# Queries out of PSUM by ScalarE, first key transfers on ScalarE's queue, and the differential keys in two steps

## The chip, the cores and the metric

The kernel runs on all 8 NeuronCores of one Trainium2 chip (two dies of four cores). Each core works on its own: there is no exchange between them. The metric is the device time of one launch in microseconds, that of the slowest core. Engines: TensorE (PE), VectorE (DVE), ScalarE (ACT), GpSimd (POOL); SyncE (SP) only issues DMAs here. Each engine runs its own instructions strictly in order, and waits on semaphores.

## The reference

Input x is 4 sequences of 1024 tokens by 128 features. In short:

```python
for l in range(4):                       # post-layernorm transformer layers
    qkv = layer_norm(x) @ Wi[l].T + bi   # (project step of the layer)
    S = q @ k.T / sqrt(8) + causal + alibi     # 16 heads of 8 features
    a = softmax(S) @ v
    x = x + a @ Wo.T + bo ; h = gelu(layer_norm(x) @ F1.T + b1)
    x = x + h @ F2.T + b2
x = x0 + final_norm(x)
y = layer_norm(x); y = (silu(y@w1*s1) * (y@w2*s2)); y = gelu(y@h1*..); y = gelu(y@h2*..)
x = layer_norm(x + y@w3*s3)              # ternary stage, 512 hidden
S1, S2 = two softmaxes of one head pair  # differential attention, no mask, 8 pairs
x = x + (S1 - lambda*S2) @ v @ Wp + bp   # lambda from four small vectors
x = layer_norm(x); top-1 of 8 experts (128 -> 512 -> 128, gelu), x = layer_norm(x + gate*expert(x))
```

The norms' places are simplified above. What matters here is that every layer makes queries, keys and values of all tokens; that the queries are (psum + bias) times 8 to the -0.5; and that queries and keys are split into three bf16 parts each, whose products stand for the f32 product.

## The kernel before, in words

Two cores share a sequence. Each computes the four causal layers and the ternary stage for all 1024 tokens, then differential attention and experts for its own half. Tokens are cut in blocks of 512, 256 and 256 (BLOCK_TILES, blocks 0 to 2); a layer's work on one block outside attention is a "side". Sides 0, 1 and 2 project layer 0 for blocks 0, 1 and 2. Block 0 has its own buffers (chain 0), blocks 1 and 2 share theirs (chain 1), so that side 2 may write its parts only when side 1's have been moved.

**A side's projection.** DVE takes stats of x (L1760), moments (L1767, L1769), POOL takes the power -0.5 (`root`, L1176), DVE normalises (L1776), PE transposes (`turn2`, L1334), ACT copies out with the norm's scale and bias (`copy`, L1541), PE multiplies by the q and k weights (`project`, L1393) and the v weights (L1404). Then `q_out` (DVE, L1802) takes q out of PSUM as f32 with bias and scale, `k_out` (ACT, L1555) does k. Of each, ACT makes the first bf16 part (`part1`, L1572), POOL (DVE for side 0) the rest (`rest`, L1183 or L1826), ACT the second part (L1579), POOL or DVE the third (L1189 or L1831). SP moves each part into `q_buf` and `k_buf` by DMA (`load`, L889): part 1 goes to three row blocks, part 2 to two, part 3 to one, so 6 DMAs each for q and k, 128 KB each for block 0. The load of a part waits for both q's and k's part.

**Attention.** A "unit" is a team of 4 heads of a block. PE makes scores with queries as rows (L1251), masks them by a small matmul (L1280), DVE takes maxima (L1692, L1686), POOL splits the maximum in two bf16 (`split`, L1100, L1102), PE transposes it (L1321), DVE copies it (L1717) and SP moves it into `q_buf` (`max_rows`, L1033). PE then makes scores with keys as rows (L1264), with the maximum already taken off, ACT takes the exponential (L1590), PE multiplies by the values (L1309).

**The order.** A planner in Python (class Plan) simulates the five queues with a cost per task, a rank per task and given start times, and the order in which it starts tasks is the order in which they are written on each engine. So a change of a cost or of a start time can change the order on every queue. In it `("landed", k)` stands for the arrival of x, with start times 3.7, 6.8 and 6.8 us for the three blocks. x comes in two DMAs (tiles 0 to 3, tiles 4 to 7), in `set_up_loads`, all on SP's queue.

**The differential keys.** After the ternary stage's last product (w3, L1441), DVE adds and takes stats for a half h of the tokens (512), moments of all four tiles (L1863, L1865), POOL the root (L1193), DVE the norms (L1870), PE one transpose group (`p_turn`, L1334), ACT one copy (L1607), PE the products pk and pq (L1454) and pv (L1462), ACT `pk1` (L1628), DVE `pk_rest` (L1875), ACT `pk2` (L1633), DVE `pk3` (L1880), and SP moves the parts (`keys`, L889). The first units of differential attention use only the keys of half 0; the later units need half 1.

## Time and profile before

| | us |
|---|---|
| median of 3 runs (lowest, highest) | 818.95 (818.59, 819.09) |
| the profiled execution, its own time | 819.64 |
| its span, slowest core (core 0) | 817.8 |
| spans of the other cores | 809.2 to 814.9 |
| busy: PE, DVE, ACT, POOL | 748.0, 602.7, 552.6, 186.3 |

The span is from the first to the last instruction of a core. Times in the rows are microseconds from the start of the span of their core; busy time is a union over an engine's instructions.

### The profile page before, as it was taken

To read this page: it belongs to the slowest core of one execution; us is meant where nothing else is said; L and a number is where in the kernel's file an instruction comes from. 1 tells how busy PE (TensorE), PEld (TensorE's weight loads), DVE (VectorE), ACT (ScalarE), POOL (GpSimd) and SP (SyncE) were. 2 spreads that over 40 slices of the span, in tenths; PEclk is the share of its full clock that TensorE was granted. 3 is DMA by queue.
4 is the path that set the end of the run, shared out by engine and by line. 5 is a ranking of instruction groups with operands and counts; after the bars stand their busy time and mean duration, and the time that the engine had idled before them with its cause. 6 is when DMAs were issued, how large, how long until landed. Compare 5 with 4: busy or idle time off the path is not lost.

```text
span 817.8 us, 22431 instructions; the slowest of 8 cores (809.2 to 817.8 us)
## 1 busy us (share of the span) xinstructions
PE 748.0 (91%) x7840; PEld 424.7 (52%) x7840; DVE 602.7 (74%) x1485; ACT 552.6 (68%) x1063; POOL 186.3 (23%) x307
## 2 busy tenths in 40 slices
PE   4599999999989999999899999988999988997996
PEld 2354465565545555545555545543554433344996
DVE  3789879898987999878899888951053688991433
ACT  2247868979785888987877888794333374778552
POOL 1213123224312231513331421230010011410000
PEclk9769999999999999999999999999999998999999
DMA  5454312010100210010210020020013120000000
GB/s 109 123 149 153 96 28 79 3 45 3 45 2 9 79 36 12 14 32 9 79 45 3 6 66 3 9 80 6 1 52 109 53 60 2 2 3 1 1 7 8
DMA packets 38569, 33.19 MB, mean 41 GB/s; under 512 B 6976, under 2 KB 33600, under 8 KB 38208
## 3 DMA queue, kind: packets, MB, share of 16 engines
q1 hardware_dynamic: 38464, 31.76, 14.1%
q8 instruction: 70, 1.15, 0.6%
q14 instruction: 35, 0.29, 0.1%
HBM read 16.23 MB, written 0.26 MB: 20 GB/s over the span
## 4 chain that ended last, share of the span: by engine, by line
PE 70%; DVE 9%; issue 8%; ACT 7%; SPq 2%; DMA 2%; POOL 1%; POOLq 0%; ACTq 0%; DVEq 0%
PE psum L1309 18%; PE psum L1251 11%; PE psum L1264 9%; PE psum L1430 7%; DVE parts L1692 6%; ACT probs L1590 5%; PE psum L1363 4%; PE psum L1371 4%; PE psum L1280 3%; SPq L889 2%; PE psum L1497 2%; PE psum L1393 2%; PE psum L1506 2%; PE psum L1420 2%; PE psum L1334 2%
## 5 line engine op out<-in xcount | busy, mean ns | idle before, releaser
L1692 DVE TENSOR_REDUCE parts<-psum 128x4 f32<-128x512 f32 (+1 forms) x704 | 402.9, 619 | 66.4 <-PE psum L1251 45.7
L1590 ACT ACTIVATE probs<-psum 128x512 f32<-128x512 f32 (+1 forms) x736 | 377.2, 586 | 110.1 <-PE psum L1264 53.8
L1251 PE MATMUL psum<-k_buf,q_buf 64*128 64x512 bf16 (+3 forms) x896 | 196.4, 344 | 14.5 <-issue 3.5
L1309 PE MATMUL psum<-probs,v_aug 128*18 128x256 f32 (+3 forms) x2816 | 192.0, 387 | 12.1 <-ACT probs L1590 11.2
L1264 PE MATMUL psum<-q_buf,k_buf 64*128 64x256 bf16 (+3 forms) x1408 | 190.5, 275 | 4.8 <-DMA q_buf<-maxT 2.4
L1251 PEld LDWEIGHTS psum<-k_buf,q_buf 64*128 64x128 bf16 x896 | 61.8, 95 | 111.6 <-ACT probs L1590 33.5
L1280 PE MATMUL psum<-eye,later 64*128 64x128 bf16 (+1 forms) x1280 | 114.2, 210 | 0.0
L1309 PEld LDWEIGHTS psum<-probs,v_aug 128*18 128x18 f32 x2816 | 65.1, 97 | 77.6 <-ACT probs L1590 26.8
L1264 PEld LDWEIGHTS psum<-q_buf,k_buf 64*128 64x128 bf16 x1408 | 73.7, 95 | 54.3 <-ACT probs L1590 18.6
L1280 PEld LDWEIGHTS psum<-eye,later 64*128 64x128 bf16 x1280 | 85.5, 97 | 20.9 <-issue 2.8
L1100 POOL CAST max_bf<-neg_max 128x8 bf16<-128x8 f32 (+1 forms) x60 | 11.9, 198 | 269.7 <-DVE neg_max L1702 243.9
L1136 POOL TENSOR_TENSOR o_rec<-o_sum,minus_one 128x16 f32<-128x16 f32 (+1 forms) x15 | 53.7, 3582 | 34.7 <-DVE o_sum L1727 34.5
L1686 DVE TENSOR_REDUCE parts<-psum 128x4 f32<-128x512 f32 (+1 forms) x96 | 54.2, 594 | 6.9 <-PE psum L1280 6.5
L1662 ACT ACTIVATE k_buf<-psum,eb 128x256 f32<-128x256 f32 x64 | 26.6, 471 | 23.9 <-PE psum L1497 22.3
L1371 PE MATMUL psum<-f,hid 128*128 128x128 f32 x256 | 38.7, 298 | 2.6 <-ACT hid L1547 1.2
L1363 PE MATMUL psum<-xnT,f 128*128 128x256 f32 (+1 forms) x96 | 37.3, 489 | 0.2 <-ACT xnT L1541 0.2
L1371 PEld LDWEIGHTS psum<-f,hid 128*128 128x128 f32 x256 | 33.4, 203 | 7.7 <-DVE parts L1692 4.0
L1741 DVE TENSOR_TENSOR x<-xb,psum 128x256 f32<-128x256 f32 (+1 forms) x24 | 12.1, 505 | 27.3 <-PE psum L1371 20.4
L1176 POOL TENSOR_TENSOR rstd<-var_eps,neg_half 128x2 f32<-128x2 f32 (+1 forms) x30 | 24.2, 808 | 28.3 <-DVE var_eps L1769 24.7
L1541 ACT ACTIVATE hid<-psum,lcols 128x256 f32<-128x256 f32 (+1 forms) x48 | 25.5, 551 | 6.3 <-PE psum L1363 5.8
L1430 PE MATMUL psum<-k_buf,th 128*128 128x512 f32 x64 | 29.0, 598 | 0.3 <-ACT k_buf L1617 0.3
L1991 DVE TENSOR_TENSOR xhat<-psum,lrows 128x256 f32<-128x256 f32 x16 | 6.8, 425 | 29.3 <-PE psum L1506 24.2
(167 smaller groups left out, 794.5 us busy)
## 6 DMA issues: line engine op xcount, KB each, us to landing
k_buf<-k_part SPq DMA_DIRECT2D x36, 128.0 KB, 2.4
q_buf<-q_part SPq DMA_DIRECT2D x60, 64.0 KB, 2.0
q_buf<-q_part SPq DMA_DIRECT2D x24, 128.0 KB, 2.4
k_buf<-k_part SPq DMA_DIRECT2D x48, 64.0 KB, 2.1
f<-in_layer_f SPq DMA_DIRECT2D x8, 256.0 KB, 3.6
th<-in_tern_h SPq DMA_DIRECT2D x2, 1024.0 KB, 7.7
f<-in_moe_w SPq DMA_DIRECT2D x8, 256.0 KB, 3.4
th<-in_moe_w SPq DMA_DIRECT2D x8, 256.0 KB, 3.1
```

The lines of the kernel that those rows point to most:

```text
L1136: nc.gpsimd.tensor_tensor(o_rec[:, p, 0:nt], sums[:, :, :, HD], minus_one[:, 0:nt, :], ALU.pow).then_inc(A["o_step"], 1)
L1251: mm = nc.tensor.matmul(b[:, col:col + m], queries_of(u)[rows, pair, r * P:(r + 1) * P], k_buf[rows, u.layer % 2, pair, kb * HALF:kb * HAL ...
L1264: mm = nc.tensor.matmul(b[:, col:col + w], k_buf[rows, u.layer % 2, pair, j * P:(j + 1) * P], queries_of(u)[rows, pair, c0:u.W], start=beg ...
L1280: return nc.tensor.matmul(dst, later[rows, turned, part, :], ones, start=False, stop=ends)
L1309: mm = nc.tensor.matmul(bank(PV_BANK)[32 * h:32 * h + SUMS, c0:u.W], v_augs[u.layer % 2][:, j, u.team // 2 * TEAM + h, (HD + 1) * u.part:( ...
L1363: nc.tensor.matmul(dst[:, 0:a.W], f1[:, a.ffn, f * P:(f + 1) * P], turned_of(a), start=True, stop=True)\
L1371: mm = nc.tensor.matmul(dst[:, token_cols(t)], hids[a.chain][:, f, token_cols(t)], f2[:, a.ffn, f, :], start=f == 0, stop=f == FT - 1)
L1430: mm = nc.tensor.matmul(dst, w[:, i, f * P:(f + 1) * P], src(h)[:, i, :], start=i == 0, stop=i == FT - 1)
L1590: nc.scalar.activation(probs[:, at % PROBS, 0:u.seen(i)], b, ACT.Exp).then_inc(A["exp_done"], 1)
L1662: nc.scalar.activation(experts_hidden(b, n)[:, f, :], src, ACT.Gelu_apprx_tanh, bias=eb1[:, n, f:f + 1])\
L1686: taken = nc.vector.tensor_reduce(parts[:, r, h:h + 3:2, c:c + m // P], b[:, 0:2 * m].rearrange("p (h c k) -> p h c k", h=2, k=P), op=ALU. ...
L1692: taken = nc.vector.tensor_reduce(parts[:, r, h, c:c + m // P], b[:, col:col + m].rearrange("p (c k) -> p c k", k=P), op=ALU.max, axis=AX.X)
```

## The change

- `q_out` moves from DVE to ACT, as Identity with scale and a bias that is already scaled. POOL makes that bias once per layer (`scale_bq`, a 128x1 operation, rank 2), after the layer's weights have landed; for layer 0 that is all three transfers of QKV0 (weights, columns, rows).
- The loads of q and of k become separate tasks. Side 0's k loads are issued from ACT's queue, all after side 0's `part2` of k; its q loads and everything else stay on SP.
- `landed` start times become 3.9, 10.9, 10.9. Side 2's first parts also follow `split(0)` of the first unit.
- PE starts with 13 matmuls of zeros after two memsets (before: 4, after all 17), and does three more after side 0's transposes.
- The differential stage's moments, root, transposes, copy and keys go in quarters (256 tokens). `keys` still moves a whole half, once both quarters are there. Half 1's queries, values and own rows follow both `pk3`.
- One small Exp on ACT after the last `pk2` (`exp_table`).
- The planner's costs of transposes (0.22 per tile to 0.03 + 0.11 per tile), of masks (0.08 per bank to 0.054 per diagonal) and of loads change.

```diff
-                at = (3.7, 6.8, 6.8)[a.blk]
+                at = (3.9, 10.9, 10.9)[a.blk]
...
-            moved = [("load", a.prev.index, part) for part in range(3)] if behind2 else []
-            add("DVE", ("q_out", k), dve_cost(W) + 0.1, [("q", k)] + done, 1, signals=("added",), frees=("q", k))
+            moved = [("load", a.prev.index, x, part) for x in "qk" for part in range(3)] if behind2 else []
+            if (l, a.blk) == (0, NBLK - 1):
+                moved.append(("split", 0))
+            if a.blk == 0:
+                add("POOL", ("scale_bq", l), 0.15, late(f"weights{l}") if l else (), 2, signals=("scaled_bq",))
+            add("ACT", ("q_out", k), act_cost(W) + 0.09, [("q", k), ("scale_bq", l)] + done, 0, signals=("emptied",), frees=("q", k))
             add("ACT", ("k_out", k), act_cost(W) + 0.09, [("k", k)] + done, 0, signals=("emptied",), frees=("k", k))
...
-                add("SP", ("load", k, part), 0.55 * (2 * (3 - part) + (part == 0 and l > 0)), [(f"part{part + 1}", k, x) for x in "qk"] + exps, 1, lands=3.0)
+                for x in "qk":
+                    add("ACT" if (k, x) == (0, "k") else "SP", ("load", k, x, part), 0.63 * (3 - part + (part == 0 and l > 0 and x == "q")),
+                        [(f"part{part + 1}", k, x)] + exps + ([("part2", k, x)] if (k, x) == (0, "k") else []), 1, lands=2.4)
...
-            masked = bool(u.diagonals("score", i))
+            marks = len(u.diagonals("score", i))
...
-            add("PE", ("score", n, i), 0.012 + cols / 2400 + 0.08 * masked, needs, 9, signals=("ring_full",), takes=True,
+            add("PE", ("score", n, i), 0.012 + cols / 2400 + 0.054 * marks, needs, 9, signals=("ring_full",), takes=True,
...
-        item(("t_turn", h), 1.25, normed, ("t_copy", h, "in"), 3)
+        item(("t_turn", h), 0.47, normed, ("t_copy", h, "in"), 3)
...
+        for i in range(2):
+            mine = range(2 * i, 2 * i + 2)
+            add("DVE", ("t_moments", h, i), 0.4, [("t_stats", h, t) for t in mine], 1, signals=("t_moments",) * 2 + ("t_var",))
+            add("POOL", ("t_root", h, i), 0.7, [("t_moments", h, i)], 0, signals=("t_rstd",))
+            for t in mine:
+                add("DVE", ("t_norm", h, t), 0.28, [("t_root", h, i)], 1, signals=("t_xhat",))
+            item(("p_turn", h, i), 0.25, [("t_norm", h, t) for t in mine], ("p_copy", h, i), 1)
+            add("ACT", ("p_copy", h, i), act_cost(2 * P), [("p_turn", h, i), ("up", h, FT - 1)], 0, signals=("emptied",),
+                frees=("p_turn", h, i))
+            item(("pk", h, i), 0.44, [("p_copy", h, i)], ("pk_rest", h, i), 1)
+            add("ACT", ("pk1", h, i), act_cost(2 * P) + 0.09, [("pk", h, i)] + was + moved, 0, signals=("pk1",))
+            add("DVE", ("pk_rest", h, i), dve_cost(2 * P), [("pk1", h, i)] + was, 1, signals=("pk_rest",), frees=("pk", h, i))
+            add("ACT", ("pk2", h, i), act_cost(2 * P) + 0.04, [("pk_rest", h, i)], 0, signals=("pk2",))
+            add("DVE", ("pk3", h, i), dve_cost(2 * P), [("pk2", h, i)], 1, signals=("pk3",))
+        copied = [("p_copy", h, i) for i in range(2)]
+        last_keys = [("pk3", h, i) for i in range(2)] if h else []
...
+            add("SP", ("keys", h, part), 0.72 * (3 - part), [(after, h, i) for i in range(2)] + end, 1, lands=2.4)
+        add("DVE", ("pq_out", h), 3 * dve_cost(HALF // 2) + 0.15, [("pq", h)] + last_keys, 1, signals=("q_step",) * 3, frees=("pq", h))
...
+    add("ACT", ("exp_table",), 0.2, [("pk2", 1, i) for i in range(2)], 0, table="exp")
...
+        def move_in(e, k, x_, part):
+            a = sides[k]
+            l, name = a.project, ("part1", "part2", f"part3{int(k == 0)}")[part]
+            task = (f"part{part + 1}", k, x_)
+            if part == 0 and l > 0 and x_ == "q":
+                u = last_of[CAUSAL, l - 1, a.blk]
+                e.wait_ge(A["exp_done"], u.st0 + len(u.st))
+                e.dma_start(q_bufs[a.blk][MAX_ROW::ROW_BLOCKS], q_extra[0, 0, :, :, a.cols]).then_inc(A[f"q_loaded{a.blk}"], 16)
+            e.wait_ge(C[name], value(name, task))
+            if x_ == "q":
+                move_part(e, part, q_parts[a.chain][:, part, 0:a.W], q_bufs[a.blk], Q_PARTS, A[f"q_loaded{a.blk}"])
+            else:
+                move_part(e, part, k_parts[a.chain][:, part, 0:a.W], k_buf[:, l % 2, :, a.cols], K_PARTS, A[f"k_loaded{a.blk}"])
...
+                    sp.wait_ge(R[name], max(value(name, (name, h, i)) for i in range(2)))
...
+                def scale_bq(l):
+                    if l:
+                        weights_landed(g, l)
+                    else:
+                        g.wait_ge(S0["qkv0"], 16 * len(QKV0))
+                    nc.gpsimd.tensor_scalar(bq[:, l:l + 1], lcols[:, l, BQ:BQ + 1], SCALE, None, ALU.mult).then_inc(C["scaled_bq"], 1)
...
+                def keep_busy(n):
+                    for t in range(n):
+                        nc.tensor.matmul(bank(PV_BANK)[:, token_cols(t)], zeros[:, :], zeros[:, :], start=True, stop=True)
...
+                    if k == 0:
+                        keep_busy(3)
...
+                pe.wait_ge(S0["memset"], 2)
+                keep_busy(13)
                 pe.wait_ge(S0["memset"], MEMSETS)
-                for t in range(4):
-                    nc.tensor.matmul(bank(PV_BANK)[:, token_cols(t)], zeros[:, :], zeros[:, :], start=True, stop=True)
...
+                def q_out(k):
+                    a = sides[k]
+                    if a.projected:
+                        name = f"part3{int(a.prev.index == 0)}"
+                        e.wait_ge(C[name], value(name, ("part3", a.prev.index, "q")))
+                    e.wait_ge(C["scaled_bq"], value("scaled_bq", ("scale_bq", a.project)))
+                    e.wait_ge(C["full"], value("full", ("q", k)))
+                    nc.scalar.activation(q32s[a.chain][:, 0:a.W], bank_of(("q", k))[:, 0:a.W], ACT.Identity, bias=bq[:, a.project:a.project + 1],
+                                         scale=SCALE).then_inc(C["emptied"], 1)
...
-                def q_out(k):
-                    a = sides[k]
-                    if a.project == 0:
-                        v.wait_ge(S0["qkv0"], 16 * len(QKV0))
-                    else:
-                        weights_landed(v, a.project)
-                    if a.projected:
-                        name = f"part3{int(a.prev.index == 0)}"
-                        v.wait_ge(C[name], value(name, ("part3", a.prev.index, "q")))
-                    v.wait_ge(C["full"], value("full", ("q", k)))
-                    nc.vector.tensor_scalar(q32s[a.chain][:, 0:a.W], bank_of(("q", k))[:, 0:a.W], lcols[:, a.project, BQ:BQ + 1],
-                                            SCALE, ALU.add, ALU.mult).then_inc(C["added"], 1)
```

## Rows read from the trace of the kernel before

**Rows 1.** The page's first line: span and the range over cores.
```profile
span 817.8 us, 22431 instructions; the slowest of 8 cores (809.2 to 817.8 us)
```
**Rows 2.** Cores: span, mean granted clock.
```profile
core 0: 817.8 us, clock 0.973
core 3: 809.2 us, clock 0.979
core 4: 814.9 us, clock 0.973
```
**Rows 3.** Timeline, core 0, start: start, duration, engine, line, tiles, count, idle before.
```profile
2.13 0.43 SPq L920 DMA_DIRECT2D lrows<-in_layer_rows  x1
...
3.00 2.07 PE L1518 MATMUL psum<-zeros 128*128 128x128 f32 x8 [3.00 <-POOL rank L938]
...
5.76 1.01 POOL L1176 TENSOR_TENSOR rstd<-var_eps,neg_half 128x4 f32<-128x4 f32 x1 [2.83 <-DVE var_eps L1769]
...
10.95 0.29 DVE L1760 BATCH_NORM_STATS2 stats<-x 128x6 f32<-128x128 f32 x1 [5.34 <-DMA x<-in_x]
11.16 1.10 DVE L1776 TENSOR_SCALAR xhat<-x,mv,rstd 128x128 f32<-128x128 f32 x4
...
12.41 1.09 PE L1334 MATMUL psum<-ident,xhat 128*128 128x128 f32 x4 [7.34 <-DVE xhat L1776]
```
**Rows 4.** DMA issues, 0 to 45 us: count, KB each, us from issue to landing.
```profile
k_buf<-k_part SPq DMA_DIRECT2D x6, 128.0 KB, 2.4
...
lrows<-in_layer_rows SPq DMA_DIRECT2D x1, 192.0 KB, 4.8
```
**Rows 5.** Timeline, core 0: side 0 from its products to the first scores.
```profile
14.52 3.75 PE L1393 MATMUL psum<-xnT,wi 128*128 128x512 f32 x4 [1.02 <-ACT xnT L1541]
...
16.68 0.75 DVE L1802 TENSOR_SCALAR q<-psum,lcols 128x512 f32<-128x512 f32 x1 [2.31 <-PE psum L1393]
...
18.31 0.69 ACT L1555 ACTIVATE k<-psum,lcols 128x512 f32<-128x512 f32 x1 [0.22 <-PE psum L1393]
...
21.36 0.63 ACT L1579 ACTIVATE k_part<-k 128x512 bf16<-128x512 f32 x1 [0.55 <-DVE k L1826]
...
26.77 0.61 SPq L889 DMA_DIRECT2D k_buf<-k_part  x1
...
30.10 0.61 PE L1251 MATMUL psum<-k_buf,q_buf 64*128 64x512 bf16 x2
```
**Rows 6.** Windows, core 0: stretch, length, busy by engine, clock, DMA share, GB/s.
```profile
20.00:30.00 10.00, 4.84 (x20) 3.76 (x18) 5.94 (x16) 4.55 (x10) 3.25 (x5) 0.83 0.63 171
37.10:40.90 3.80, 0.22 (x3) 0.04 (x1) 2.59 (x6) 1.55 (x4) 1.81 (x5) 0.50 0.08 19
46.00:48.00 2.00, 2.00 (x18) 1.11 (x15) 1.76 (x4) 1.78 (x4) 0.42 (x2) 0.50 0.38 99
60.00:530.00 470.00, 450.29 (x5652) 253.05 (x5647) 413.44 (x993) 378.36 (x729) 137.34 (x200) 0.99 0.14 38
670.10:735.00 64.90, 59.28 (x567) 23.93 (x571) 61.56 (x127) 42.51 (x86) 14.17 (x30) 0.95 0.02 4
```
**Rows 7.** Chain of waits, core 0, 34 to 45 us: start, us, what.
```profile
34.69 3.75 DMA k_buf<-k_part
...
39.67 0.62 POOL k L1183
...
43.05 1.77 DMA q_buf<-maxT
```
**Rows 8.** Timeline, core 3, PE: first scores and first transposed scores.
```profile
27.97 0.61 PE L1251 MATMUL psum<-k_buf,q_buf 64*128 64x512 bf16 x2
...
40.35 0.61 PE L1264 MATMUL psum<-q_buf,k_buf 64*128 64x512 bf16 x2 [1.25 <-DVE parts L1692]
```
**Rows 9.** Timeline, core 0: differential keys of half 1.
```profile
659.90 1.12 PE L1454 MATMUL psum<-xnT,dwi 128*128 128x512 f32 x2
...
665.24 1.84 SPq L889 DMA_DIRECT2D q_buf<-q_part  x3
...
667.17 0.54 SPq L889 DMA_DIRECT2D k_buf<-k_part  x1
...
670.52 5.57 DVE L1692 TENSOR_REDUCE parts<-psum 128x4 f32<-128x512 f32 x9 [3.54 <-PE psum L1251]
```
**Rows 10.** All of L1802, core 0: durations ns min/median/max, forms.
```profile
L1802 DVE TENSOR_SCALAR q<-psum,lcols x12: 462/484/752, 16.7 to 467.6; 128x256 f32<-128x256 f32 x8, 128x512 f32<-128x512 f32 x4
```

More of the change, by code:

```diff
@@ L502, in make_plan @@
             weights = late(f"weights{l}") if l else [("landed", 0)]
-            item(("turn2", k), 0.22 * nt, norm(k, "second", nt, here) + weights + (behind if a.ffn is None else []), ("copy", k, "turn2"))
+            item(("turn2", k), 0.03 + 0.11 * nt, norm(k, "second", nt, here) + weights + (behind if a.ffn is None else []), ("copy", k, "turn2"))
             add("ACT", ("copy", k, "turn2"), act_cost(W) + 0.17, [("turn2", k)], 0, signals=("emptied",), frees=("turn2", k))
@@ L528, in attend @@
         for i, b in enumerate(u.banks):
-            masked = bool(u.diagonals("score", i))
+            marks = len(u.diagonals("score", i))
             needs = []
             if u.causal:
-                needs = [("load", into[u.layer, blk].index, part) for blk in range(u.blk + 1) for part in range(3)]
+                needs = [("load", into[u.layer, blk].index, x, part) for blk in range(u.blk + 1) for x in "qk" for part in range(3)]
             else:
@@ L642, in make_plan @@
-        add("DVE", ("pk_rest", h), dve_cost(HALF), [("pk1", h)] + was, 1, signals=("pk_rest",), frees=("pk", h))
-        add("ACT", ("pk2", h), act_cost(HALF) + 0.04, [("pk_rest", h)], 0, signals=("pk2",))
-        add("DVE", ("pk3", h), dve_cost(HALF), [("pk2", h)], 1, signals=("pk3",))
+        was = [("pk3", 0, i) for i in range(2)] if h else []
+        moved = [("keys", 0, part) for part in range(3)] if h else []
+        for i in range(2):
[12 more added lines that the diff above has]
+            add("DVE", ("pk3", h, i), dve_cost(2 * P), [("pk2", h, i)], 1, signals=("pk3",))
@@ L1645, in lambda_exp, with exp_table @@
                     nc.scalar.activation(lam_exp[:, :, :], lam_sum[:, :, :], ACT.Exp).then_inc(S0["lambda_exp"], 1)
+                def exp_table():
+                    nc.scalar.activation(lam_exp[:, 0, :], neg_half[:, 0:HEADS // 2], ACT.Exp)
                 def own_copy(what, dst):
```

167 lines of the change are left out of this document (76 added, 91 removed).

## The prediction

> **What bounds the kernel now.** I read the page's first line and the cores first: the slowest core is core 0 with 817.8 us, core 3 needs 809.2 [rows 1, 2]. The reader should see that 8.6 us lie between cores that run the same program, so part of the metric is bad luck of one core. The windows come next. From 60 to 530 us (the causal layers) PE is busy for 450.3 of 470 us, DVE for 413.4, ACT for 378.4 [rows 6]: PE bounds there, and 19.7 us of its idle time is all that a better order could win. From 670.1 to 735 us (the later units of differential attention) DVE is busy for 61.6 of 64.9 us, so DVE bounds there, and whoever starts that stretch earlier moves the end. In the first 60 us nothing is full: here latency bounds. The timeline of that start shows where. Side 0's root ends at 5.76 + 1.01 = 6.77 us, but its norms start at 11.16, since DVE has been given the stats of side 1 ahead of them, and these wait 5.34 us for the second half of x [rows 3]. The first products of side 0 then take 3.75 us, its parts are ready at 21.36 + 0.63 = 21.99, SP issues side 0's last key part at 26.77 after all the others, and the first scores start at 30.10 [rows 5]. The chain of waits shows the next two links: side 1's last key part lands at 38.44; side 2's splits then occupy POOL up to 40.29, ahead of the split of the first maximum; and the first maximum's transfer begins only at 43.05, behind three DMAs of side 2, and lands at 44.8 [rows 7]. PE is busy for 0.22 us of the 3.8 from 37.1 on, its granted clock reads 0.50 there, and at 46 to 48 us it is busy all the time and still at 0.50, the lower level of 1.2 GHz [rows 6].
>
> **The change part by part.** The sum is made for core 0 against its span of 817.8. The execution's own time was 819.64, so 1.84 lie around the span; the median of the runs is 0.69 below that execution.
>
> *Start times of `landed`.* With 10.9 for x's second half, DVE gets side 0's norms first. They would start at 6.8 and not at 11.16. Against it stands `scale_bq` of layer 0: it has no predecessor, so it becomes POOL's first task, ahead of side 0's root, and waits for the rows of QKV0, which land at 2.13 + 4.8 = 6.93 [rows 3, 4]. No 128x1 scaling by POOL is in the trace; it lies between nothing and the 1.01 us of the four-column root; I take 0.2, as its work is small and without a power. So root goes to 7.13 to 8.15, the norms (1.10) to 9.3, PE's transposes start at 9.4 in place of 12.41 [rows 3]: 3.0 us, where 4.4 would have been there without the POOL wait.
>
> *Warm PE.* The 8 records of the 4 zero matmuls took 2.07 us, so 13 take 6.7 us at that rate and end near 8 [rows 3]. The products of side 0 took 3.75 us for 4 records of 512 columns; two of the same shape take 1.12 late in the kernel, so four take 2.24 [rows 5, 9]. The zeros can save those 1.5 us and 0.4 on the transposes, or nothing if PE falls back in the pause before 9.4. The three more behind the transposes have two records each, 6 x 0.26 = 1.6 us at the slow rate, beside ACT's copy; in the slow case they outlast it and delay the products by about 0.6. I take 1.0 for all of it, bounds -0.6 and 1.9.
>
> *Side 0's parts and loads.* q_out costs 0.75 on DVE; on ACT I take k_out's 0.69 for the same shape [rows 5]. ACT now has two outs and four parts of 0.63 in one row: 2 x 0.69 + 4 x 0.63 = 3.9 us. k's last split stays the end: before, from the transposes to the end of k's second part 21.99 - 12.41 = 9.6 us. The second part of k waited in it for DVE, which did the values first [rows 5]; without q_out on DVE I take 8.8, and 7.8 with the warm products. So ACT can issue k's loads from 17.2 on. Six issues of 0.64 (0.61 and the gap) put the last at 20.4, landing 2.4 later [rows 4, 5]: 22.8. But ACT also holds side 1's copy, outs and parts, with the better rank: between 0 and 0.56 + 2 x 0.48 + 4 x 0.42, about 3.2 us, fall between the loads; I take 1.7. First scores at 24.5, bounds 22 to 27.5, against 30.10: 5.6 us, the 3.0 above and 2.6 from warm products and the second queue. SP, free of k's six, sends side 1's parts at once and they land well before the 38.4 of before; side 2 comes earlier by as much.
>
> *The first maximum.* From first scores to first transposed scores core 0 needs 44.82 + 0.1 - 30.10 = 14.8 us, core 3 only 12.4 [rows 5, 7, 8]. `split(0)` is now ahead of side 2's parts, which takes POOL's part (up to 2.3 us) away. Side 2's first load may still be put on SP just before `max_rows(0)`: 0 to 1.9 us. I take core 3's figure less a little, 12.0, bounds 11 to 14. First transposed scores at 36.5 in place of 44.9, which is 8.4 us, of which 2.8 are this step's.
>
> *The clock after it.* PE runs busy at half clock for several us after the pause [rows 6]. If the pause goes, that work is done in half the time: up to 4 us for eight such us. But DVE is busy for 1.76 of 2.00 us there, and I take 1.5, bounds 0 and 4.
>
> *q_out on ACT in later layers.* DVE loses 4 x 0.75 + 8 x 0.48 = 6.9 us [rows 10], ACT gains 4 x 0.69 + 8 x 0.47 = 6.5. In the PE-bound layers both have room (56 and 91 us in 470). Nothing on the path; if ACT's exponentials behind the new instruction waited for it in full, it would cost those 6.5. `scale_bq(l)` could hold POOL up if weights come late; from layer 1 on they are issued long ahead. Nothing.
>
> *Quarter steps.* With half 1's keys, DVE idles for 3.54 us up to 670.5, the longest wait of this stretch, and it is the wait for PE's first scores on the new keys. The last key part is issued at 667.17, held behind three q DMAs (665.24 + 1.84) [rows 9]. In the changed order the q's follow `pk3`, so that is 1.9 us. The quarters overlap root, norms, copy and keys of one quarter with the other: 1 to 2 us more. DVE cannot win more than its idle 3.54. I take 2.5, bounds 0 and 3.5: if the quarters are interleaved with maxima as the halves were, only overhead is left. `exp_table` costs 0.2 on ACT, hidden by PE work. Half 0's quarters lie beside PE-bound products: nothing.
>
> *New costs in the planner.* Transposes and masks are priced otherwise, so the order of every queue changes. I know no direction: 0, bounds -3 and +3.
>
> Sum for core 0: 5.6 + 2.8 + 1.5 + 2.5 = 12.4, span 805.4. Core 4, 814.9 before [rows 2], did not have core 0's late x and may now be last; its clock and key terms are the same 4.0, and if its start gives about 6, less than core 0's 8.4, it comes to 804.9. So the slowest core stays near 805. Own time 805.4 + 1.84 = 807.2, less 0.7: **806.5 us**.
>
> The Trainium skill (DMA: Bandwidth & Descriptors, Issuing engines are not separate DMA queues) says that DMAs from SP and ACT run on the same 16 engines and interleave, so that a second issuer saves only issue time, usually small beside the transfer. It speaks against the second queue; its form here is rival C.
>
> **The rivals.** *A: the start gives only a part.* ACT becomes the bound of the start: k's loads stand behind side 1's work and side 2's load still goes before `max_rows(0)`. First scores at 27.5, first transposed scores 14 later, 41.5: 3.4 in place of 8.4, no clock gain: 812.5. For it: six ACT items of side 1 with better rank. Against it: they fall in a time when ACT was mostly idle. *B: all of it.* First scores at 22, transposed at 33.5, clock 3, keys 3.5: 11.4 + 3 + 3.5 = 17.9, so 801. *C: the transfers bound, not their issue.* While SP alone issued, the DMA share was 0.63 at 171 GB/s [rows 6], so full is about 271 GB/s, and the 12 DMAs of 128 KB (1.57 MB) need 5.8 us; against the 3.9 of six issues that adds 1.9: 808.4. Against it: q's parts are made earlier than k's, so they overlap little. *D: slower.* The rewritten order costs more than the start gives: its place is 60 to 530 us, its price PE's idle time there, and it decides once the 19.7 us become over 32. With 19.7 nearly doubled, by 16.5: 806.5 + 16.5, 823. For it: every queue is ordered anew, and an in-order ACT with another waiting instruction per side is in front of the exponentials. Against it: the new prices of masks and transposes stand nearer to durations than before, and the move alone is worth 6.5 at most. *E: nothing.* The start's gain is eaten by 12 of such idle time: 819.
>
> **How the numbers follow.** Forecast 0.5, A 0.17, B 0.14, C 0.06, D 0.08, E 0.05. The range takes the forecast, A, B and C: 800 to 814. Under 0.2% (1.6 us) this kernel's measurement cannot tell from no change. Faster: forecast, A, B, C and a part of E, 0.88; within 0.2%: 0.04; slower: 0.08.
>
> **What would show it.** Side 0's norms start at 8.1 to 8.3 (not 11.2) and POOL's root at 7.1; the products take about 2.3 us; first scores 22 to 27.5; first transposed scores 34 to 39; the clock reads 1.00 in the 10 us after those; PE's idle time from there to 530 stays near 20; DVE's wait ahead of half 1's scores is under 1.5 us. The prediction is wrong if PE's idle time in the causal layers moves by more than 5 us either way, or if the spread between cores stays 8 us with other cores than core 0 last.

## The result

The changed kernel takes 816.63 us in the median of its 10 runs, the kernel before 819.36 in 10 runs beside it. In some executions cores of a die run at a granted clock of 0.81 for a stretch (from about 50 to 170 us in most of the profiles, and from about 775 us on in cores 2 and 3 of `p_b_turn`); such cores and executions are left out of every figure from here on, which leaves one execution of six each for the times of `p_start` and `p_sq_mul`. Without them the medians are 816.5 and 819.0 us, and the ratio is 0.9971, 95% interval 0.9958 to 0.9983. The change is faster, but by 2.4 us where 12.4 were forecast, and its time lies above the range's 814.

The page's first line and four of the cores of the changed kernel, to be read against [rows 1, 2]:

```profile
span 815.1 us, 22492 instructions; the slowest of 8 cores (808.9 to 815.1 us)
```
```profile
core 0: 814.3 us, clock 0.970
core 1: 809.1 us, clock 0.976
...
core 4: 815.1 us, clock 0.970
core 5: 808.9 us, clock 0.976
```

Core 4 is last now, and has gained nothing (814.9 before); core 0 gained 3.5 us. The timeline of core 4's start (start, duration, engine, line, tiles, count, idle before) shows why, against [rows 3 to 5]:

```profile
8.63 0.23 POOL L1198 TENSOR_SCALAR bq<-lcols 128x1 f32<-128x1 f32 x1 [5.70 <-DMA lrows<-in_layer_rows]
8.82 1.04 POOL L1203 TENSOR_TENSOR rstd<-var_eps,neg_half 128x4 f32<-128x4 f32 x1
9.89 1.12 DVE L1832 TENSOR_SCALAR xhat<-x,mv,rstd 128x128 f32<-128x128 f32 x4 [4.41 <-POOL rstd L1203]
...
11.16 1.09 PE L1366 MATMUL psum<-ident,xhat 128*128 128x128 f32 x4 [5.07 <-DVE xhat L1832]
...
13.32 2.84 PE L1427 MATMUL psum<-xnT,wi 128*128 128x512 f32 x4
...
18.64 0.56 ACT L1577 ACTIVATE xnT<-psum,lcols 128x256 f32<-128x256 f32 x1
...
20.11 0.47 ACT L1592 ACTIVATE q<-psum,bq 128x256 f32<-128x256 f32 x1 [0.91 <-PE psum L1427]
...
20.49 0.62 ACT L1622 ACTIVATE k_part<-k 128x512 bf16<-128x512 f32 x1
...
21.51 0.62 ACTq L901 DMA_DIRECT2D k_buf<-k_part  x1
...
26.38 0.54 ACTq L901 DMA_DIRECT2D k_buf<-k_part  x1
...
30.28 0.61 PE L1283 MATMUL psum<-k_buf,q_buf 64*128 64x512 bf16 x2 [3.17 <-DMA k_buf<-k_part]
```

The first row is the new instruction. It works for 0.23 us, but has kept POOL waiting for 5.70 us, and side 0's root stands behind it though its input is ready at 5.48 (VectorE's row of 5.31 and 0.17). The row of 20.11 is side 1's queries, already in ScalarE's queue ahead of side 0's last split of the keys (20.49), and it waited 0.91 us for PE. The six key transfers start at 21.51 and the last at 26.38, and the first scores come at 30.28: core 4's were at 27.2 before. Its first transposed scores start at 42.77.

The layers' windows on core 0 (columns as in [rows 6]):

```profile
60.00:530.00 470.00, 451.42 (x5652) 255.07 (x5651) 407.90 (x990) 384.60 (x741) 138.73 (x202) 1.00 0.14 36
670.00:735.00 65.00, 58.67 (x586) 23.56 (x589) 61.71 (x135) 43.25 (x88) 16.49 (x31) 0.95 0.01 2
```

PE's idle time in the layers is 18.6 us, as before (19.7), and DVE still bounds the last stage. In the ternary block and at the new keys, core 0's timelines for PE, SP and DVE show what the quarter steps did:

```profile
610.82 8.80 PE L1464 MATMUL psum<-hid,th 128*128 128x512 f32 x16 [2.00 <-DVE hid L1881]
...
659.73 3.81 SPq L901 DMA_DIRECT2D k_buf<-k_part  x6
...
664.30 3.75 SPq L901 DMA_DIRECT2D q_buf<-q_part  x6
...
666.98 5.47 DVE L1748 TENSOR_REDUCE parts<-psum 128x4 f32<-128x512 f32 x9 [1.50 <-PE psum L1283]
```

The last three rows answer [rows 9]: all six keys now leave ahead of the queries, and DVE waits 1.50 us, not 3.54. The first row is new: PE stands still for 2.00 us ahead of the second half of the ternary block, at a place where it had no gap.

**A fall of the clock costs 1.7 us of PE's time; it comes behind waits, but not behind all of them.** Windows of core 0 between 358 and 373 us:

```profile
358.00:362.00 4.00, 3.70 (x53) 1.64 (x54) 2.56 (x5) 3.84 (x6) 0.00 (x0) 1.00 0.02 5
362.00:366.00 4.00, 2.90 (x33) 2.04 (x29) 3.34 (x7) 3.97 (x5) 0.00 (x0) 0.98 0.00 1
366.00:369.00 3.00, 3.00 (x18) 2.26 (x16) 1.23 (x3) 1.18 (x3) 0.39 (x2) 0.50 0.00 0
369.00:373.00 4.00, 4.00 (x44) 2.92 (x38) 3.96 (x7) 1.85 (x4) 0.00 (x0) 0.97 0.00 0
```

PE's timeline there:

```profile
363.38 0.33 PE L1283 MATMUL psum<-k_buf,q_buf 64*128 64x384 bf16 x1 [0.20 <-DVE parts L1748]
...
363.98 1.16 PE L1403 MATMUL psum<-f,hid 128*128 128x128 f32 x8 [0.20 <-DVE parts L1748]
365.53 0.40 PE L1283 MATMUL psum<-k_buf,q_buf 64*128 64x384 bf16 x2 [0.39 <-DVE parts L1748]
...
366.39 2.07 PE L1403 MATMUL psum<-f,hid 128*128 128x128 f32 x8
```

After several waits of 0.2 to 0.4 us for DVE's maxima (PE is busy for 2.90 of 4.00 us), the clock reads 0.50, the level of 1.2 GHz, for some 3.4 us, and the same eight matmuls take 2.07 us in place of 1.16. PE counts as busy all through it. In 10 us windows such a place shows as 0.83:

```profile
360.00:370.00 10.00, 8.90 (x96) 6.15 (x93) 6.85 (x14) 7.59 (x11) 0.39 (x2) 0.83 0.01 2
410.00:420.00 10.00, 9.78 (x134) 5.82 (x131) 8.77 (x26) 8.56 (x19) 2.51 (x5) 1.00 0.03 9
```

10 us x (1 - 0.83) is 1.7 us. I call the sum of length x (1 - clock) over such windows from 60 to 770 us a core's clock loss. It comes in steps of 1.7 us, and which core has how many steps differs though all run one program. Waits alone don't say where. In the kernel before, core 0's clock fell at 105.1 us and core 2's did not at the same place, though core 2 was the less busy of the two (core 0, then core 2):

```profile
101.00:105.00 4.00, 3.29 (x40) 1.68 (x38) 3.62 (x8) 3.95 (x5) 0.00 (x0) 1.00 0.33 77
```
```profile
100.00:104.00 4.00, 3.13 (x30) 1.98 (x28) 3.63 (x7) 3.97 (x4) 0.00 (x0) 1.00 0.36 101
```

What decides between the two is not shown. Before, core 0 lost 8.5 and core 3 5.1; with the 4.5 us of their starts (first transposed scores at 44.9 and 40.4) that accounts for 7.9 of the 8.6 us between them, which the prediction called bad luck without saying what it consists of.

### The profile page after: what moved, and what is told of

The parts are those of the page before. It is cut to its first block, busy times and chain, and to the rows that moved or that the text cites. A ratio compares the mean times of both kernels' runs of the same rounds, so it can differ in the third digit from the quotient of the medians.

```text
span 815.1 us, 22492 instructions; the slowest of 8 cores (808.9 to 815.1 us)
## 1 busy us (share of the span) xinstructions
PE 750.2 (92%) x7868; PEld 427.7 (52%) x7868; DVE 593.4 (73%) x1479; ACT 557.8 (68%) x1082; POOL 188.6 (23%) x313
## 4 chain that ended last, share of the span: by engine, by line
PE 72%; DVE 9%; ACT 7%; issue 7%; DMA 1%; ACTq 0%; SPq 0%; POOL 0%; POOLq 0%; DVEq 0%
PE psum L1341 19%; PE psum L1283 11%; PE psum L1296 9%; PE psum L1464 7%; DVE parts L1748 7%; ACT probs L1633 5%; PE psum L1403 4%; PE psum L1312 4%; PE psum L1395 4%; PE psum L1533 2%; PE psum L1366 2%; PE psum L1427 2%; PE psum L1542 2%; PE psum L1454 2%; PE psum L1361 1%
## 5 line engine op out<-in xcount | busy, mean ns | idle before, releaser
L1748 DVE TENSOR_REDUCE parts<-psum 128x4 f32<-128x512 f32 (+1 forms) x704 | 402.7, 619 | 76.9 <-PE psum L1283 49.8
L1341 PE MATMUL psum<-probs,v_aug 128*18 128x256 f32 (+3 forms) x2816 | 192.3, 387 | 10.9 <-ACT probs L1633 9.6
L1296 PE MATMUL psum<-q_buf,k_buf 64*128 64x256 bf16 (+3 forms) x1408 | 187.9, 275 | 5.9 <-ACT probs L1633 3.0
L1312 PE MATMUL psum<-eye,later 64*128 64x128 bf16 (+1 forms) x1280 | 116.3, 209 | 0.0
L1296 PEld LDWEIGHTS psum<-q_buf,k_buf 64*128 64x128 bf16 x1408 | 72.6, 95 | 54.5 <-ACT probs L1633 25.7
L1742 DVE TENSOR_REDUCE parts<-psum 128x4 f32<-128x512 f32 (+1 forms) x96 | 53.7, 592 | 6.9 <-PE psum L1312 5.7
L1403 PE MATMUL psum<-f,hid 128*128 128x128 f32 x256 | 36.8, 287 | 2.3 <-DVE parts L1748 1.4
L1403 PEld LDWEIGHTS psum<-f,hid 128*128 128x128 f32 x256 | 31.1, 191 | 8.0 <-issue 3.6
L1203 POOL TENSOR_TENSOR rstd<-var_eps,neg_half 128x2 f32<-128x2 f32 (+1 forms) x30 | 24.4, 812 | 34.0 <-DVE var_eps L1825 32.6
L1797 DVE TENSOR_TENSOR x<-xb,psum 128x256 f32<-128x256 f32 (+1 forms) x24 | 12.1, 505 | 25.6 <-PE psum L1403 19.2
L2036 DVE TENSOR_TENSOR xhat<-psum,lrows 128x256 f32<-128x256 f32 x16 | 6.8, 424 | 29.3 <-PE psum L1542 24.2
```

The lines of the kernel that those rows point to most:

```text
L1296: mm = nc.tensor.matmul(b[:, col:col + w], k_buf[rows, u.layer % 2, pair, j * P:(j + 1) * P], queries_of(u)[rows, pair, c0:u.W], start=beg ...
L1312: return nc.tensor.matmul(dst, later[rows, turned, part, :], ones, start=False, stop=ends)
L1341: mm = nc.tensor.matmul(bank(PV_BANK)[32 * h:32 * h + SUMS, c0:u.W], v_augs[u.layer % 2][:, j, u.team // 2 * TEAM + h, (HD + 1) * u.part:( ...
L1403: mm = nc.tensor.matmul(dst[:, token_cols(t)], hids[a.chain][:, f, token_cols(t)], f2[:, a.ffn, f, :], start=f == 0, stop=f == FT - 1)
L1742: taken = nc.vector.tensor_reduce(parts[:, r, h:h + 3:2, c:c + m // P], b[:, 0:2 * m].rearrange("p (h c k) -> p h c k", h=2, k=P), op=ALU. ...
L1748: taken = nc.vector.tensor_reduce(parts[:, r, h, c:c + m // P], b[:, col:col + m].rearrange("p (c k) -> p c k", k=P), op=ALU.max, axis=AX.X)
```

## The experiments

One table serves them all. Times are in us, and the columns from "scores" to "span" are means over the undisturbed cores of the profiled execution. "Scores" and "transposed" are the starts of the first scores and of the first transposed scores. "Layers" runs from there to the first product of the gated block. "Ternary" runs from the first product with w3 to the last (both halves). "Loss" is the clock loss. "Span, all" is the mean span of the undisturbed cores over all executions on record. "Time" is the median of the undisturbed runs where there is a ratio, else the one run; that of `p_a_noqout` is of its five lowest, and its wide interval holds two of 820 and 821 too. The kernel before ran beside each.

| kernel | scores | transposed | layers | ternary | loss | span | span, all | time | ratio to before, interval |
|---|---|---|---|---|---|---|---|---|---|
| before | 28.8 | 42.1 | 508.1 | 49.9 | 6.2 | 812.6 | 812.2 | 817.0 to 819.0 | 1 |
| changed | 28.4 | 40.9 | 507.1 | 53.7 | 7.4 | 811.7 | 811.8 | 816.5 | 0.9971 (0.9958 to 0.9983) |
| p_start (cores 2, 3, 6, 7) | 24.4 | 36.9 | 502.8 | 49.8 | 5.1 | 803.0 | 802.7 | 805.0 | one run |
| p_qout | 27.6 | 42.0 | 510.4 | 49.8 | 4.7 | 814.9 | 814.7 | 818.8 | 1.0021 (1.0007 to 1.0035) |
| p_quarters | 27.9 | 41.2 | 508.1 | 53.7 | 6.4 | 811.8 | 811.8 | 816.9 | 0.9994 (0.9982 to 1.0006) |
| p_costs | 27.7 | 41.3 | 513.3 | 49.8 | 9.8 | 819.0 | 817.8 | 824.8 | 1.0101 (1.0069 to 1.0133) |
| p_b_mask | 28.3 | 41.9 | 509.8 | 49.8 | 6.2 | 814.5 | 813.9 | 820.8 | 1.0027 (1.0009 to 1.0046) |
| p_b_turn (cores 4 to 7) | 28.2 | 41.7 | 506.7 | 49.8 | 8.9 | 813.0 | 811.3 | 816.9 | 0.9990 (0.9977 to 1.0004) |
| p_a_root | 25.6 | 38.1 | 507.3 | 53.4 | 7.2 | 808.9 | 809.1 | 812.9 | 0.9957 (0.9940 to 0.9973) |
| p_a_mul | 27.5 | 39.9 | 507.0 | 50.9 | 8.1 | 809.0 | 809.1 | 812.9 | 0.9952 (0.9940 to 0.9965) |
| p_a_noqout | 24.2 | 36.5 | 505.8 | 53.0 | 6.0 | 806.0 | 806.5 | 810.3 | 0.9946 (0.9910 to 0.9983) |
| p_sq_mul (cores 0 to 5) | 24.2 | 36.7 | 503.6 | 50.9 | 7.1 | 802.6 | 802.0 | 804.0 | one run |
| p_c_both | 25.8 | 38.2 | 507.5 | 50.9 | 7.2 | 807.4 | 806.9 | 811.1 | 0.9919 (0.9904 to 0.9933) |
| p_c_all | 24.3 | 36.7 | 505.8 | 50.9 | 5.3 | 804.3 | 804.2 | 807.2 | 0.9879 (0.9863 to 0.9895) |

How far to trust a mean: `p_quarters`, `p_costs`, `p_b_mask` and `p_b_turn` start as the kernel before does, and their first scores lie between 27.7 and 28.8; `p_a_mul` starts as the changed kernel does and has 27.5 for its 28.4. So a difference of under 1 us in the first two columns says nothing.

**The four parts alone.** Each kernel is the one before with one part of the diff: the start (times of `landed`, the zeros, the loads one by one, side 0's keys from ScalarE's queue, `split(0)` ahead of side 2), the queries on ScalarE, the quarter steps, or the new prices.

```diff
 p_start
-                at = (3.7, 6.8, 6.8)[a.blk]
+                at = (3.9, 10.9, 10.9)[a.blk]
...
+                    add("ACT" if (k, x) == (0, "k") else "SP", ("load", k, x, part), ...
 p_qout
-            add("DVE", ("q_out", k), ...
+            add("ACT", ("q_out", k), act_cost(W) + 0.09, [("q", k), ("scale_bq", l)] + done, ...
 p_quarters
-        item(("pk", h), 0.87, [("t_copy", h, "out")], ("pk_rest", h), 1)
+            item(("pk", h, i), 0.44, [("p_copy", h, i)], ("pk_rest", h, i), 1)
 p_costs
-            item(("turn", k), 0.22 * nt, ...
+            item(("turn", k), 0.03 + 0.11 * nt, ...
-            ... 0.012 + cols / 2400 + 0.08 * masked
+            ... 0.012 + cols / 2400 + 0.054 * marks
```

> The kernel before, with the start alone (start times 3.9, 10.9, 10.9; q and k loads apart, side 0's k loads on ScalarE's queue; side 2 behind the first maximum's split; 13 and 3 zero matmuls), q_out still on VectorE. Theory 1 (in the changed kernel the POOL wait of the bias scaling and a busy ScalarE held the start up): without both, the first transposed scores come at 38 to 39.5 us in the mean over cores (before 42.1, changed 40.9), total 3 to 4 us faster. Rival (the key loads on ScalarE's queue and their landing set the start, whatever q_out does): 40.5 to 41.5, total 1 us faster.

> The kernel before, with q_out on ScalarE and the bias scaled by POOL alone. Theory 1: no difference outside the start, and none in it either, as x's second half is waited for anyway: total within 1 us. Rival (another waiting instruction ahead of the exponentials): the step from the first transposed scores to the ternary stage (508.1 us in the mean) grows by 2 us or more, total 2 us slower.

> The kernel before, with the differential stage in quarters alone (moments, root, norms, transposes, copy, keys in 256-token steps, half 1's queries, values and own rows behind its last key split). Theory 1 (the quarters of half 0 cost what those of half 1 give): from the first w3 product to the last one the mean over cores grows by 3 to 4 us (49.9 before), with PE waiting about 2 us for DVE's last product of the gates and its clock falling behind that; from the last w3 to the first scores on half 1's keys it shrinks by 3 us (20.2 before); total within 1.5 us of before. Rival (the loss in this stretch is the planner's new prices, not the quarters): the first stretch stays at 49.9, and this kernel is 2 to 3 us faster than before.

> The kernel before, with the planner's new prices of transposes and masks alone (no instruction changed, only their order). Theory 1: the causal layers move by under 1 us; the end of the later units is reordered as in the changed kernel (last scores 2 us later, last transposed scores 2 us earlier), total within 1 us of before. Rival (the new prices do the harm in the ternary stage): its stretch from first to last w3 grows by 3 us, total 3 us slower.

The start alone is worth what the prediction had for it: first scores at 24.4 (forecast 24.5), first transposed scores at 36.9 (36.5), the time 805.0. The expectation written for this run, 3 to 4 us faster, was far too low. The queries on ScalarE alone cost 0.2% (the rival held, and theory 1's "no difference" missed). The quarter steps alone cost nothing that can be told (theory 1 held). The new prices alone cost 1.0%, about 8 us of the slowest core's time, where both theories had 3 at most. In mean spans over all executions that is -9.5, +2.5, -0.4 and +5.6, together -1.8; the whole change gave -0.4. So the gain did come, and other parts took it back.

Alone, the prices are the largest of these, and PE's idle time doesn't show it. Core 3 from its first transposed scores to the gated block, in the kernel before and with the new prices (one fence each):

```profile
40.40:547.80 507.40, 483.74 (x6079) 270.87 (x6079) 438.61 (x1056) 408.23 (x785) 146.53 (x214) 0.99 0.15 43
```
```profile
41.70:557.60 515.90, 491.91 (x6079) 273.19 (x6079) 434.76 (x1056) 410.11 (x786) 147.20 (x214) 0.98 0.16 42
```

The same 6079 matmuls: idle 23.7 against 24.0 us, but busy 8.2 us longer. In the 10 us windows of the layers this core lost 1.7 us to the clock before and 5.1 with the new prices (0.83 or 0.85 at 100, 130 and 360 us). Over all cores the clock loss rises by 3.6 of the 7.2 us that follow the first transposed scores, but only by 1.3 of the 5.2 us by which the layers grow. The larger part there is lost overlap between the score matmuls. PE's busy time in both kinds of scores alone (the records that read or write `q_buf`), over the same two stretches of core 3:

```profile
40.40:547.80 507.40, 215.12 (x1886) 0.99 0.15 43
```
```profile
41.70:557.60 515.90, 220.56 (x1886) 0.98 0.16 42
```

It is the same 1886 records, and their two largest groups last as long as before (mean 383 and 272 ns before, 382 and 273 with the new prices). Busy time counts a stretch in which two of them run at once only once, so 5.4 us more of it means that fewer ran at once. In the mean over the eight cores it goes from 214.9 to 220.7, and in `p_qout` to 217.1. The ends of matmuls are modelled in the profile, but their starts say the same: counted from each start to the next start of any matmul, scores and masks take 214.7 us before and 220.0 with the new prices. So the order of the queues decides how many scores overlap.

**Which price.** `p_b_mask` and `p_b_turn` take one new kind of price each: the second edit of `p_costs` above, and the first (with the same change at the other transpositions).

> The kernel before with the new price of a masked bank alone (0.054 us for each marked block in place of 0.08 for a bank that has any). Both new kinds of price together made it slower by 1.0% (8.1 us). Theory 1, the mask price does the harm, because it makes banks of several diagonal blocks dearer and others cheaper and so puts scores of another unit first: 824 to 827. Theory 2, the transposition price does it: 816 to 819.5. If each does a part: between, near 821.

> The kernel before with the new prices of transpositions alone (0.03 + 0.11 for each tile in place of 0.22 for each; 0.47 in place of 1.25 for half a block). Theory 1, the mask price does the harm: 816 to 819.5. Theory 2, the transposition price does it: 823 to 827. Rival of both: any change of prices gives another order, and the effect of two such changes doesn't add up; then the two runs' differences do not sum to 8 us within 2.

Neither theory held in both runs (`p_b_turn` lies where theory 1 put it, `p_b_mask` does not), and their rival did: the mask price costs 0.27%, the transposition price nothing (0.9990, its interval holds 1), and both together 1.0%. +2.2 and -0.8 us don't add up to 8. What the last stage needs does follow one of them: from the first scores on half 1's keys to the last it takes 64.4 us before and 64.1 with the mask price, but 68.0 with the transposition price. Of those 3.6 us, 1.7 are one more fall of the clock (loss 5.1 against 3.4 in that stretch), and 2.2 us come back behind it, where the last transposed scores start 14.1 us after the last scores and not 16.3. For the layers, new prices are a draw of another order, with its own number of overlapping scores and of falls of the clock.

**Behind the DMA, or the move itself.** Three kernels undo one thing of the changed one: `p_a_root` puts the bias scaling of layer 0 behind side 0's root on POOL, `p_a_noqout` takes the queries on VectorE again and scales no bias, `p_a_mul` keeps half 0's query, value and pass-through products behind the last products of half 1's hidden columns.

```diff
 p_a_root
-                add("POOL", ("scale_bq", l), 0.15, late(f"weights{l}") if l else (), 2, ...
+                add("POOL", ("scale_bq", l), 0.15, late(f"weights{l}") if l else [("root", 0, "second")], 2, ...
 p_a_noqout
-            add("ACT", ("q_out", k), act_cost(W) + 0.09, [("q", k), ("scale_bq", l)] + done, 0, ...
+            add("DVE", ("q_out", k), dve_cost(W) + 0.1, [("q", k)] + done, 1, ...
 p_a_mul
-        last_keys = [("pk3", h, i) for i in range(2)] if h else []
+        last_keys = [("pk3", h, i) for i in range(2)] if h else [("mul", 1, FT - 1)]
```

> The changed kernel, with the bias scaling of layer 0 placed behind side 0's root on POOL, no other order changed. Theory 1 (POOL's first task holds side 0 up until the rows of QKV0 land): first scores 1.5 to 2.5 us earlier (28.4 in the mean before), total 1.5 to 2.5 us faster than the changed kernel (816.6), so 814 to 815. Rival (the key loads on ScalarE's queue and the DMA engines set the first scores): both stay within 0.5.

> The changed kernel with q_out back on VectorE and no bias scaling. Theory 1 (q_out's move and its POOL task are what holds the start up, where the start alone had its first transposed scores at 36.5): first transposed scores at 36.5 to 37.5 in place of 40.9, total 4 to 6 us faster, 811 to 813. Rival (the new prices spoil the start's order too): 39 to 41, and 815 to 817.

> The changed kernel, with half 0's queries, values and own rows behind mul 1, 3 in the planner. Theory 1 (PE's 2 us of waiting for that product and its clock's fall behind it cost the 3.8 us): first to last w3 product 50 us in place of 53.7, total about 3.5 us faster, 813. Rival (that time is slack for the later units, which DVE bounds): the stretch shrinks and the total stays at 816 to 817.

With the root first, core 0's timeline reads:

```profile
5.46 1.01 POOL L1203 TENSOR_TENSOR rstd<-var_eps,neg_half 128x4 f32<-128x4 f32 x1 [2.53 <-DVE var_eps L1825]
6.50 1.12 DVE L1832 TENSOR_SCALAR xhat<-x,mv,rstd 128x128 f32<-128x128 f32 x4 [1.19 <-POOL rstd L1203]
6.92 0.27 POOL L1198 TENSOR_SCALAR bq<-lcols 128x1 f32<-128x1 f32 x1 [0.46 <-DMA lrows<-in_layer_rows]
...
22.35 0.54 ACTq L901 DMA_DIRECT2D k_buf<-k_part  x1
...
25.65 0.61 PE L1283 MATMUL psum<-k_buf,q_buf 64*128 64x512 bf16 x2 [2.57 <-DMA k_buf<-k_part]
```

The order of one 0.27 us instruction is worth 1.8 to 2.7 us at the first scores (from 28.4, or from the 27.5 of `p_a_mul` with the same start, to 25.7), and all of it reaches the end: the mean span over all executions falls by 2.7, and by 2.2 from `p_a_mul` to `p_c_both`. With the queries on VectorE, core 0's timeline reads:

```profile
5.72 1.01 POOL L1192 TENSOR_TENSOR rstd<-var_eps,neg_half 128x4 f32<-128x4 f32 x1 [2.78 <-DVE var_eps L1807]
...
15.45 2.11 ACTq L898 DMA_DIRECT2D k_buf<-k_part  x3
...
21.09 0.54 ACTq L898 DMA_DIRECT2D k_buf<-k_part  x1
...
24.63 0.39 PE L1272 MATMUL psum<-k_buf,q_buf 64*128 64x512 bf16 x2
```

The last key transfer is issued 1.3 us earlier still than with the root first. So of the some 4 us by which the queries' move delays the first scores (28.4 against 24.2), about 2.7 are POOL's wait and 1.5 what is left with the root first, where ScalarE's queue holds the queries. In the layers the move costs 1.3 us beside the new prices (507.1 against 505.8) and 2.3 beside the old ones (510.4 against 508.1); taking out the clock losses of the layers (1.5 and 0.0, 0.2 and 1.9), 0 and 4.0: it depends on the order that it falls into. All three kernels gained somewhat more than their theory 1 had.

With half 0's products held back, PE's timeline on core 0 reads:

```profile
607.65 10.54 PE L1464 MATMUL psum<-hid,th 128*128 128x512 f32 x24 [0.94 <-DVE hid L1881]
```

The wait of 2.00 us is 0.94, no fall of the clock follows, and the ternary products take 50.9 us, not 53.7. Of that 2.8, 2.1 are lost again between the first and the last score on the new keys (68.5 against 66.4), 1.5 of them to the clock. Part of the fall of the mean span comes from first scores that were 0.9 us earlier in this execution, where the edit changes nothing.

**Versions that beat both.** `p_sq_mul` is the start and the quarter steps at the old prices, with half 0's products held back. `p_c_both` is the changed kernel with both ordering edits, `p_c_all` is it with the queries on VectorE and the second edit.

> The kernel before with the start and the quarters, but q_out on VectorE and the old prices; half 0's queries, values and own rows are placed behind the last product of the gates (mul 1, 3) in VectorE's order. Theory 1 (the start is worth 12 us, half 1's quarters 3, half 0's lose 3.8 only by their place in VectorE's order): first transposed scores at 36.5 us, from first to last w3 product 50 us, from there to the first scores on half 1's keys 17; total 802 to 804. Rival (the gain of the start is lost again in any kernel whose end is changed, as time before the ternary stage is slack): 810 or more.

> The changed kernel with both ordering edits at once: the scaling of layer 0's bias stands behind side 0's root on POOL, and half 0's query, value and pass-through products stand behind the last products of half 1's hidden columns. Theory 1, each cost has its own place and the two add up: the mean span over the cores was 811.7 for the changed kernel, 808.9 with the first edit and 809.0 with the second, so 806.1 here, and a time near 811. Theory 2, every edit gives another order of the whole kernel with its own number of falls of the clock (1.7 us each), and the sum is lost in that: mean span 807.5 to 811, time 812 to 816. In both, first scores at 25.7 and 50.9 us from the first product of the gated half 1 to its last.

> The changed kernel with the queries taken out of PSUM by VectorE as before (and no bias scaled ahead), and half 0's query, value and pass-through products behind the last products of half 1's hidden columns. Theory 1: 2.8 us less than the 809.2 of the same kernel without the second edit, 806.5; mean span 803 to 804. Theory 2, the gain is given back when the later units start earlier, as 2.1 of 2.8 us were in the changed kernel: 808.5, mean span 805.3. Rival: against the version with the old prices (804.0) the new prices cost nothing here, then 804.

`p_sq_mul` came out as its theory 1 had it (36.7 us and 804.0). `p_c_both` reached 811.1 as the additive theory had it, though its mean span, 807.4, is 1.3 above that theory's 806.1. `p_c_all` took 807.2 (expected 806.5, or 808.5 if the gain is given back) and is the best with an interval: 1.2% less than before, 9.9 us, where 12.4 had been forecast for the change. Its page and two of its cores:

```profile
span 805.5 us, 22485 instructions; the slowest of 8 cores (803.3 to 805.5 us)
```
```profile
core 5: 805.5 us, clock 0.978
...
core 7: 803.4 us, clock 0.980
```

Its eight cores lie within 2.2 us: none of them has a fall of the clock in the layers, and each has three or four later. Against it, `p_sq_mul`, the same kernel with the old prices, has a mean span 1.7 us lower and the fastest run, 804.0, but one run only.

These kernels also say what each part costs in the company of the others, which isn't what it costs alone. In mean spans over all executions, the changed kernel has 811.8; with the queries back on VectorE 806.5 (5.3 less); with half 0's products held back too 804.2 (2.3 less); with the old prices too 802.0 (2.2 less). In the changed kernel the queries' move was the largest cost, and the prices took 2.2 us, not the 5.6 that they take alone.

## Why the prediction was wrong

The sum for the slowest core was 8.4 at the first transposed scores and 4.0 behind them. Measured from the slowest core to the slowest: 44.9 to 42.8, so 2.1, and 772.9 to 772.3 us behind it, 0.6. That leaves 6.3 and 3.4 missing. The step that failed most is the queries' move to ScalarE, counted as a gain for the start and as nothing behind it; next come half 0's quarter steps and the new prices, both counted as nothing.

**Start times of `landed`** named the POOL wait, and sized it by one core: rows landing at 6.93, as core 0's did before. In the changed kernel they landed between 5.7 (core 3) and 8.6 us (core 4), and in this execution the slowest core is the one that has the late landing. PE's transposes start at 11.16 on core 4 and not at 9.4: 1.8 us. The further error is that the wait was accepted as 1.4 us of a fixed price, when it makes side 0's root wait, on every core, for a transfer that it doesn't need (in `p_a_root` the root runs ahead of it).

**Warm PE** (1.0): the products take 2.84 us, 0.9 less than before. Right.

**Side 0's parts and loads** is the term of the start that failed most. From the transposes to the end of the keys' second part it put 7.8 us; it took 20.49 + 0.62 - 11.16 = 9.95, since DVE does q's rest, side 1's norms, values and q's third part ahead of the keys' rest (19.16), and side 1's copy and queries stand in ScalarE's queue: 2.15 more. The first issue comes 0.4 after the split. From the first issue to the last it put 3.2 + 1.7 = 4.9 and measured 4.87: right. The last transfer landed 3.49 us after its issue, where 2.4 was put: 1.1 more, and the scores started 0.4 behind it. 1.8 + 2.15 + 0.4 + 1.1 + 0.4 = 5.8, which is 30.3 against 24.5. With VectorE taking the queries the forecast time came out (24.2 in `p_a_noqout`, 24.4 in `p_start`), so the failing link is the queries' move, taken as a relief for DVE: it put its own wait and side 1's ahead of the keys.

The longer landing is where rival C was partly right. The DMA issues between 0 and 45 us on core 4 (count, KB, median us to landing), against 2.4 in [rows 4]:

```profile
k_buf<-k_part ACTq DMA_DIRECT2D x6, 128.0 KB, 3.7
```

By the Trainium skill (DMA: Bandwidth & Descriptors, Issuing engines are not separate DMA queues), DMAs of both issuers run on the same engines and interleave, and the row agrees: each took 1.3 us longer. But only the last one's 1.1 us count, and in `p_start`, with two issuers as well, the first scores were still at 24.4. No run takes the second queue away alone, so what it is worth by itself is not shown.

**The first maximum** put 12.0 us; core 4 took 42.77 - 30.28 = 12.5. That is right in size. **The clock after it** put 1.5: the clock in the 10 us after the first transposed scores reads 0.68 on core 4 and read 0.56 on it before, 1.2 us. That is near by luck: the clock was to read 1.00 once the start came earlier, and on core 0 of `p_c_all`, whose first transposed scores come at 36.4, it reads 0.55, as it did before. In the mean over the cores the loss from the first transposed scores to 60 us is 4.2 us before, 3.6 in the changed kernel and 4.3 in `p_c_all`, so the earlier start brought no clock gain of its own.

```profile
42.80:52.80 10.00, 9.91 (x102) 5.32 (x104) 8.24 (x20) 5.43 (x10) 0.68 (x3) 0.68 0.58 146
```

**Quarter steps.** For half 1 2.5 us were put; from the end of the ternary products to the first scores on the new keys it went from 20.2 to 17.2: 3.0. Wrong was the sentence on half 0, "nothing". Its cover is gone where its query, value and pass-through products now run at once, ahead of half 1's hidden columns: DVE is then busy with half 0's keys, queries and values, and PE waits for it (the 2.00 us), the clock falls once more, and the ternary products take 3.8 us longer. `p_quarters` shows both numbers without the rest of the change, `p_a_mul` takes the second away.

**New prices** put 0 with bounds of 3: alone they cost 8 us of time and 5.6 of mean span, beyond the bound, and 2.2 of mean span in the company of the other parts. **Queries in later layers** put 0, up to 6.5: alone 2.3. Its cost at the start counted in, the queries' move took 5.3 us of mean span in the changed kernel, the largest of all.

**The rivals.** A was the nearest (ScalarE's queue bounds the start; scores at 27.5, transposed 41.5; the means are 28.4 and 40.9), but had 812.5, since it left the gain of the keys in (its own terms, 3.4 and 2.5 off 819.0, give 813.0). D's and E's mechanism, a worse order of the layers, was real too, and their test for it was not: PE's idle time there stayed at 18.6 where 32 was the point of decision, and stayed near 24 us on the same stretch of `p_costs`, which is 1.0% slower. For the same reason the sentence that 19.7 us of idle time is all that a better order could win was wrong: a fallen clock and lost overlap are both busy time, and the order sets both.

What stays open: why one place with waits brings a fall of the clock and another doesn't; what in the planner's prices makes scores overlap less; and why the order made with the new transposition prices brings one more fall in the last stage.

## What to carry to other kernels

Before an instruction without predecessors goes onto an in-order engine, ask which transfer it waits for and who stands behind it: a 0.23 us scaling cost 2 to 3 us because side 0's root was behind it, and moving it behind the root gave that back. When an order is planned from prices, changing a price is a change of the whole order: measure it alone and in company, and don't put it at nothing. Where PE bounds, its idle time is not enough to compare two orders. Read beside it the granted clock in windows of 10 us (each fall cost 1.7 us here), and the busy time of the same matmuls, which grows where fewer of them overlap (5.4 us here).

## What the runs showed of the hardware

- A run of waits of 0.2 to 0.4 us, with PE busy for 2.90 of 4.00 us, was followed by some 3.4 us at the granted clock 0.50; eight matmuls of 128x128 took 2.07 us there and 1.16 before it. A fall came with one pause of 2.00 us too, at 611 us. At another place core 2 was busy for 3.13 of 4.00 us and its clock stayed at 1.00, where core 0's fell.
- Cores with one program differ in how often the clock falls (clock loss 3.4 to 8.5 us before the change, 3.4 to 10.2 after), and in the profiled executions that with the start is most of the spread between them.
- The same 1886 score matmuls, with the mean durations of their largest groups unchanged, kept PE busy for 215.12 us in one order and 220.56 us in another, as fewer of them ran at once.
- The same 192 KB transfer, issued at 2.12 us, let its reader start between 5.7 and 8.6 us after the start of the span, by core.
- A transfer of 128 KB issued by ScalarE while SP issued others took 3.7 us to land, where 2.4 was the median with SP alone.
